# A macaron block on one core: the list schedule that orders the engines gets a searched distance per stage and group

## The edit

Durations and landing times in the model are set anew (for instance `decay` 0.6 to 0.71, `norm` of a batch 1.2 to 1.92, `up_a` and `up_b` 0.72 to 0.75, the late inputs 28 to 36). `AHEAD`, which was a zero for each of 14 groups and batches, becomes a table of some 300 numbers, one for each stage and group (for expert blocks and sets of blocks one per group), that is added to `rest` of each of its steps. `level`, used by the rule that keeps the shared PSUM bank from a deadlock, stays without it. The instructions that the engines issue are the same; their order on each engine is what follows from the schedule.

```diff
-AHEAD = (0,) * (2 * NG + B + 1)
+LATE_COST, SWAP_COST = 3, 4
+AHEAD = {
+    ('x_in', 0): -60, ('x_in', 1): 3, ('x_in', 2): 39, ('x_in', 3): 53, ('late_in',): -327, ('zero_in',): -44,
...
+    ('scan', 0): -81, ('C', 0): -681, ('read', 0): -1821, ('y_add', 0): 439, ('gate_y', 0): 153,
...
-        op("in", 0.0, ("x_in", b), lag=3.0 + 8 * (b > 0))
-    op("in", 0.0, ("late_in",), lag=28.0)
+        op("in", 0.0, ("x_in", b), lag=4.5 + (24.5 + b) * (b > 0))
+    op("in", 0.0, ("late_in",), lag=36.0)
...
-                op("ACT", 0.6, ("decay", b, s, i), ("sp_dt", b, i), b == 0 and ("a_neg",), b == 0 and ("split_lo", E - 1),
+                op("ACT", 0.71, ("decay", b, s, i), ("sp_dt", b, i), b == 0 and ("a_neg",), b == 0 and ("split_lo", E - 1),
...
+def kin(step):
+
+    stage = step[0]
+    if stage in ("stats", "rstd", "nmr", "norm"):
+        return step[:3]
+    if stage in ("load_x", "turn_x", "x_hi", "x_rest", "x_lo", "evac", "store"):
+        return stage, GROUP_OF[step[1]]
+    if stage in ("up_a", "act", "up_b", "h", "turn_h", "hT", "down"):
+        return stage, set_of(step[1])[0]
+    if stage in ("load_w", "split_hi", "split_lo"):
+        return (stage,)
+    return step[:2]
...
-    level = dict(rest)
-    for s in ops:
-        rest[s] += AHEAD[of[s]]
+def plan(ahead=AHEAD):
+
+    ops = steps()
+    then, level = distances(ops)
+    rest = {s: level[s] + ahead.get(kin(s), 0) for s in ops}
...
-                                     key=lambda o: 3 * o[0] + 4 * o[1] - rest[o[2]])
+                                     key=lambda o: LATE_COST * o[0] + SWAP_COST * o[1] - rest[o[2]])
```

More of the change, by code:

```diff
@@ L80 @@
 LOOK = 0.3
-AHEAD = (0,) * (2 * NG + B + 1)
-def plan():
-    ops, of, home = {}, {}, [2 * NG + B]
+LATE_COST, SWAP_COST = 3, 4
+AHEAD = {
+    ('x_in', 0): -60, ('x_in', 1): 3, ('x_in', 2): 39, ('x_in', 3): 53, ('late_in',): -327, ('zero_in',): -44,
+    ('w2_in',): -383, ('split_hi',): -32, ('split_lo',): 10, ('a_neg',): -129, ('conv_w',): 24,
+    ('stats', 'ffn', 0): -180, ('rstd', 'ffn', 0): 142, ('nmr', 'ffn', 0): 63, ('norm', 'ffn', 0): -58,
+    ('turn', 0): 9, ('xT', 0): -151, ('gate', 0): 19, ('score', 0): -148, ('choose', 0): 66, ('rank', 0): 410,
+    ('place', 0): 49, ('regs', 0): 394, ('scatter', 0): 40, ('weigh', 0): -392, ('gate_exp', 0): 52,
+    ('load_x', 0): 33, ('turn_x', 0): -380, ('x_hi', 0): 221, ('x_lo', 0): -913, ('up_a', 0): 930, ('act', 0): -64,
+    ('h', 0): -58, ('turn_h', 0): -1, ('hT', 0): -282, ('down', 0): -230, ('evac', 0): 83, ('gather', 0): -34,
+    ('combine', 0): -198, ('stats', 'ffn', 1): 182, ('nmr', 'ffn', 1): 168, ('norm', 'ffn', 1): 5, ('turn', 1): -13,
+    ('xT', 1): 280, ('score', 1): -62, ('rank', 1): 1273, ('place', 1): 383, ('regs', 1): 207, ('scatter', 1): 42,
+    ('weigh', 1): 304, ('gate_exp', 1): 164, ('load_x', 1): 6, ('turn_x', 1): -29, ('x_hi', 1): 41, ('up_a', 1): -28,
+    ('up_b', 1): -914, ('act', 1): -111, ('h', 1): 1, ('turn_h', 1): 2, ('hT', 1): 4, ('down', 1): -370,
+    ('evac', 1): -13, ('store', 1): -16, ('gather', 1): 75, ('combine', 1): 3, ('stats', 'ffn', 2): -423,
+    ('rstd', 'ffn', 2): 8, ('nmr', 'ffn', 2): 136, ('norm', 'ffn', 2): 140, ('turn', 2): 265, ('gate', 2): -637,
+    ('score', 2): 120, ('choose', 2): -5, ('place', 2): 3, ('regs', 2): -63, ('scatter', 2): -245, ('weigh', 2): 378,
+    ('gate_exp', 2): 415, ('load_x', 2): 219, ('turn_x', 2): -974, ('x_hi', 2): -205, ('x_lo', 2): 52,
+    ('up_a', 2): -686, ('up_b', 2): 48, ('act', 2): -136, ('h', 2): -90, ('turn_h', 2): 630, ('hT', 2): 106,
+    ('down', 2): -1220, ('evac', 2): 60, ('combine', 2): -728, ('stats', 'ffn', 3): 6, ('nmr', 'ffn', 3): -221,
+    ('turn', 3): 19, ('xT', 3): 17, ('gate', 3): 70, ('score', 3): -260, ('rank', 3): 155, ('place', 3): 54,
+    ('regs', 3): 279, ('scatter', 3): -584, ('weigh', 3): -168, ('gate_exp', 3): -94, ('load_x', 3): -11,
+    ('turn_x', 3): 7, ('x_hi', 3): -347, ('x_lo', 3): 1, ('up_a', 3): 556, ('up_b', 3): 173, ('act', 3): -799,
+    ('h', 3): 612, ('turn_h', 3): -142, ('hT', 3): -25, ('down', 3): 22, ('store', 3): 18, ('gather', 3): -74,
+    ('combine', 3): -962, ('out', 0): 45, ('out', 1): -463, ('stats', 'ffn', 4): 121, ('rstd', 'ffn', 4): 40,
+    ('nmr', 'ffn', 4): 1, ('norm', 'ffn', 4): -55, ('turn', 4): -455, ('xT', 4): -797, ('score', 4): 1,
+    ('choose', 4): 43, ('rank', 4): -22, ('place', 4): 209, ('regs', 4): -1, ('scatter', 4): 52, ('weigh', 4): 25,
+    ('gate_exp', 4): -867, ('load_x', 4): 5, ('turn_x', 4): -17, ('x_hi', 4): -507, ('up_a', 4): -577, ('up_b', 4): 6,
+    ('act', 4): -27, ('h', 4): -62, ('turn_h', 4): 184, ('hT', 4): 170, ('down', 4): -283, ('evac', 4): -4,
+    ('store', 4): 267, ('gather', 4): -1, ('combine', 4): 452, ('out', 2): -55, ('stats', 'ffn', 5): -17,
+    ('nmr', 'ffn', 5): -1, ('norm', 'ffn', 5): 92, ('turn', 5): -288, ('xT', 5): -17, ('gate', 5): -65,
+    ('score', 5): -11, ('choose', 5): 57, ('rank', 5): 123, ('place', 5): -59, ('scatter', 5): 38, ('weigh', 5): 297,
+    ('gate_exp', 5): -208, ('load_x', 5): 7, ('x_hi', 5): -47, ('x_lo', 5): -8, ('up_a', 5): -515, ('up_b', 5): 224,
+    ('act', 5): 74, ('h', 5): -81, ('turn_h', 5): -206, ('down', 5): 7, ('evac', 5): 90, ('store', 5): -259,
+    ('gather', 5): 160, ('combine', 5): -555, ('out', 3): -45, ('stats', 'mid', 0): 75, ('rstd', 'mid', 0): -12,
+    ('nmr', 'mid', 0): 1, ('norm', 'mid', 0): 280, ('turn_mid', 0): -20, ('xm', 0): 62, ('conv', 0): -31,
+    ('u', 0): 422, ('x_dbl', 0): 33, ('dt_low', 0): 74, ('bc_hi', 0): -1, ('dt_proj', 0): 169, ('dt_z', 0): 329,
+    ('sp_exp', 0): 630, ('sp_ln', 0): 97, ('sp_one', 0): -43, ('sp_mask', 0): 274, ('sp_dt', 0): 6, ('dtu', 0): 59,
+    ('y_begin', 0): 49, ('in_proj', 0): -64, ('z', 0): -97, ('B', 0): -37, ('drive', 0): -1177, ('decay', 0): -141,
+    ('scan', 0): -81, ('C', 0): -681, ('read', 0): -1821, ('y_add', 0): 439, ('gate_y', 0): 153,
+    ('out_proj', 0): -866, ('out_add', 0): 51, ('stats', 'mid', 1): 22, ('rstd', 'mid', 1): -8, ('nmr', 'mid', 1): 63,
+    ('norm', 'mid', 1): 363, ('turn_mid', 1): -219, ('xm', 1): 70, ('conv', 1): 219, ('u', 1): 45, ('x_dbl', 1): 258,
+    ('dt_low', 1): -684, ('bc_hi', 1): 229, ('bc_lo', 1): -183, ('bc', 1): -50, ('dt_proj', 1): -97, ('dt_z', 1): 35,
+    ('sp_exp', 1): 28, ('sp_ln', 1): 14, ('sp_one', 1): -925, ('sp_mask', 1): -31, ('sp_rest', 1): -88,
+    ('sp_dt', 1): 150, ('dtu', 1): 4, ('y_begin', 1): 35, ('in_proj', 1): 378, ('z', 1): -53, ('B', 1): -49,
+    ('drive', 1): 2, ('decay', 1): -1123, ('scan', 1): -733, ('C', 1): 8, ('read', 1): -512, ('y_add', 1): 87,
+    ('gate_y', 1): 2, ('out_proj', 1): 32, ('out_add', 1): 89, ('nmr', 'mid', 2): 2, ('norm', 'mid', 2): 99,
+    ('turn_mid', 2): -58, ('xm', 2): -103, ('conv', 2): -56, ('u', 2): -478, ('x_dbl', 2): 135, ('dt_low', 2): -358,
+    ('bc_hi', 2): 58, ('dt_proj', 2): 205, ('dt_z', 2): -140, ('sp_exp', 2): -380, ('sp_ln', 2): 194,
+    ('sp_mask', 2): -190, ('sp_rest', 2): 212, ('sp_dt', 2): -98, ('dtu', 2): 197, ('y_begin', 2): 211, ('B', 2): 27,
+    ('drive', 2): -4, ('decay', 2): -560, ('scan', 2): -495, ('C', 2): -7, ('read', 2): -312, ('y_add', 2): -14,
+    ('gate_y', 2): 2, ('out_proj', 2): -9, ('out_add', 2): -73, ('stats', 'mid', 3): -14, ('rstd', 'mid', 3): 88,
+    ('nmr', 'mid', 3): 146, ('norm', 'mid', 3): 67, ('turn_mid', 3): 644, ('conv', 3): 91, ('u', 3): 9,
+    ('x_dbl', 3): 9, ('dt_low', 3): -245, ('bc_hi', 3): 147, ('bc_lo', 3): -299, ('bc', 3): -13, ('dt_proj', 3): -162,
+    ('dt_z', 3): -16, ('sp_exp', 3): -939, ('sp_ln', 3): -646, ('sp_one', 3): -90, ('sp_mask', 3): 64,
+    ('sp_dt', 3): -230, ('y_begin', 3): 16, ('in_proj', 3): 214, ('z', 3): 57, ('B', 3): -1385, ('drive', 3): 106,
+    ('decay', 3): -1081, ('scan', 3): -15, ('C', 3): 153, ('read', 3): -478, ('y_add', 3): 406, ('gate_y', 3): 216,
+    ('out_proj', 3): 302, ('out_add', 3): -185,
+}
@@ L88, in op, with steps @@
+def steps():
+    ops = {}
     def op(engine, us, step, *after, lag=0.0, alone=False, table=None, holds=None, frees=False):
-        of[step] = home[0]
         ops[step] = (engine, us, [a for a in after if a], lag, alone, table, holds, frees)
     for b in range(B):
-        op("in", 0.0, ("x_in", b), lag=3.0 + 8 * (b > 0))
-    op("in", 0.0, ("late_in",), lag=28.0)
-    op("in", 0.0, ("zero_in",), lag=14.0)
-    op("in", 0.0, ("w2_in",), lag=36.0)
+        op("in", 0.0, ("x_in", b), lag=4.5 + (24.5 + b) * (b > 0))
+    op("in", 0.0, ("late_in",), lag=36.0)
+    op("in", 0.0, ("zero_in",), lag=18.0)
+    op("in", 0.0, ("w2_in",), lag=30.0)
@@ L97, in plan @@
     for e in range(E):
         op("SP", 0.1, ("load_w", e), e >= STAGING and ("split_lo", e - STAGING), e > 0 and ("load_w", e - 1),
-           lag=4.0 + 2.4 * min(e, 3))
+           lag=4.0 + 1.9 * e + (2 if e >= 4 else 0))
         op("ACT", 1.05, ("split_hi", e), ("load_w", e))
@@ L113, in plan @@
         two, one = n >= 2, n >= 1
-        home[0] = NG + B + n
         batches = range(t0 // TILES, t1 // TILES)
```

(44 more changed lines are left out.)

## The program it belongs to

```python
x = x + 0.5 * ffn(layernorm(x), gate_w, w1, w2, w3)
x = x + mamba(layernorm(x), in_proj_w, conv_w, ...)
x = x + 0.5 * ffn(layernorm(x), gate_w, w1, w2, w3)
# x: 4 x 512 x 128.  ffn: top 2 of 8 experts per token, by sparse mixer,
#   h = silu(x @ w1[e].T) * (x @ w3[e].T);  out += w_tok * (h @ w2[e].T),  F = 512
# mamba: DI = 256 channels, DS = 16 states:
#   u = silu(conv(in_proj(x)));  dt = softplus(dt_proj(x_proj(u)))
#   state = state * exp(dt * A) + dt * u * B;  y = sum over states of state * C, + u * D
#   out = (y * silu(z)) @ out_proj_w.T
```

## Baseline

| | before |
|---|---|
| device time, median of 3 | 799.54 us (799.38 to 799.58) |
| the profiled execution's own time | 798.88 us |
| span of the profile | 796.7 us |
| TensorE matmul, busy | 494.6 us (62%) |
| VectorE, busy | 563.8 us (71%) |
| ScalarE, busy | 440.3 us (55%) |
| GpSimd, busy | 321.3 us (40%) |
| granted TensorE clock, mean | 0.809 |

### Its profile

How to read it: one execution, slowest core, us unless ns; L and a number is a source line. 1 busy time by engine, 2 the same in 40 slices (tenths; PEclk the granted TensorE clock), 3 DMA queues, 4 the chain that set the end, 5 groups by cost and what they waited for, 6 DMA issues and landing times. The chain is left out here.

```text
span 796.7 us, 8988 instructions
## 1 busy us (share of the span) xinstructions
PE 494.6 (62%) x2468; PEld 351.5 (44%) x2468; DVE 563.8 (71%) x854; ACT 440.3 (55%) x635; POOL 321.3 (40%) x226
## 2 busy tenths in 40 slices
PE   1099459977659868421644742228777871789990
PEld 1078347754435556100212310017454751668980
DVE  5623325359998989999987999998977796533421
ACT  3354255687858978622348563137897860445540
POOL 1500430717452332657433359733333238530303
PEclk9999869987979999655855755559987985799996
DMA  9810120121100000001000000100000001421201
GB/s 318 317 37 14 50 66 24 60 61 47 30 4 21 14 14 14 26 10 27 1 0 1 0 17 24 53 13 1 27 14 24 14 28 36 105 65 54 73 28 49
DMA packets 41021, 35.50 MB, mean 45 GB/s; under 512 B 3976, under 2 KB 35984, under 8 KB 40976
## 3 DMA queue, kind: packets, MB, share of 16 engines
q1 hardware_dynamic: 36880, 26.54, 10.4%
q0 software_dynamic: 4096, 8.40, 3.8%
HBM read 19.72 MB, written 15.20 MB: 44 GB/s over the span
## 5 line engine op out<-in xcount | busy, mean ns | idle before, releaser
L631 POOL TENSOR_TENSOR y<-y,prod 128x1024 f32<-128x1024 f32 x64 | 153.5, 2398 | 209.8 <-DVE prod L1197 182.7
L1188 DVE TENSOR_TENSOR_SCAN state<-ring 128x512 f32<-128x512 f32 x128 | 186.0, 1486 | 4.9 <-ACT ring L780 2.7
L1124 DVE TENSOR_TENSOR h<-act,ps_b 128x512 f32<-128x512 f32 x106 | 72.6, 684 | 107.3 <-PE ps_b L846 76.9
L880 PE MATMUL ps_d<-w_sb,hT 128*128 x848 | 120.9, 287 | 18.6 <-ACT hT L700 17.5
L880 PEld LDWEIGHTS ps_d<-w_sb,hT 128*128 128x128 f32 x848 | 111.4, 198 | 38.2 <-issue 33.3
L780 ACT ACTIVATE ring<-dt,a_neg 128x512 f32<-128x512 f32 x128 | 86.2, 714 | 64.0 <-DVE state L1188 63.6
L603 POOL DMA_INDIRECT x_slots<-normed,slot x64 | 69.0, 1078 | 122.8 <-DVE slot L1083 105.9
L694 ACT ACTIVATE act<-ps_a 128x512 f32<-128x512 f32 x106 | 63.3, 597 | 69.6 <-DVE h L1124 40.2
L615 POOL DMA_INDIRECT y_got<-y_slots,slot x64 | 67.2, 1050 | 83.0 <-DMA y_slots<-y_sorted 62.5
L700 ACT ACTIVATE hT<-ps_t 128x512 f32<-128x512 f32 x106 | 63.0, 595 | 43.7 <-PE ps_t L868 43.5
L1197 DVE TENSOR_TENSOR prod<-state,ps_C 128x1024 f32<-128x1024 f32 x64 | 78.0, 1218 | 7.0 <-PE ps_C L932 3.0
(11 more groups left out here) (127 smaller groups left out, 831.2 us busy)
## 6 DMA issues: line engine op xcount, KB each, us to landing
x_sorted<-x_slots SPq DMA_DIRECT2D x22, 256.0 KB, 2.8
y_slots<-y_sorted SPq DMA_DIRECT2D x22, 256.0 KB, 2.2
ring<-w SPq DMA_DIRECT2D x8, 512.0 KB, 7.7
x_slots<-y_got SPq DMA_DIRECT2D x4, 512.0 KB, 9.3
w_sb<-w SPq DMA_DIRECT2D x8, 256.0 KB, 8.1
x_sorted<-x_slots SPq DMA_DIRECT2D x6, 192.0 KB, 2.5
y_slots<-y_sorted SPq DMA_DIRECT2D x6, 192.0 KB, 2.0
res<-x SPq DMA_DIRECT2D x4, 256.0 KB, 11.1
```

Source lines behind the costliest of these rows:

```text
L631: nc.gpsimd.tensor_tensor(y[:, :, :], y[:, :, :], prod[:, n % 2], ALU.add).then_inc(y_added, 1)
L880: last = nc.tensor.matmul(tile(ps_d, j), hT[:, f * 128:(f + 1) * 128], w2_sb[:, bass.ds(e, 1), f, :], start=(f == 0), stop=(f == FC - 1))
L1124: TT(h[:, q % 2, :], act[:, :], ps_b[q % 2][:, :], ALU.mult).then_inc(h_done, 1)
L1188: nc.vector.tensor_tensor_scan(state_sb[:, i, :], decay[:, n % RING_A, i * L:(i + 1) * L], drive[:, i, :], 0.0, ALU.mult, ALU.add).then_in ...
```

## Measured

The edit cost 1.8% of the run time.

The changed kernel took 815.07 us (median of 4 runs, 814.72 to 816.09) against 799.56 us for the kernel before on the same chip: a ratio of 1.018, 95% interval 1.0137 to 1.0223. It is slower by 1.8%, clear of the noise.

What follows compares the result with a forecast made beforehand. VectorE was taken to be nearly full through the scans, and expert blocks to set the pace behind them; 799.5 - 15 - 17 = 767.5 us, predicted as 768 us, range 745 to 791.

Steps and rivals of the forecast that it cites:

- the work of each engine doesn't change, so the change can only gain by overlapping: Whole kernel: engine work stays the same, so gains come only from overlapping the first and last regime with the middle one.
- The sum: Whole kernel: 799.5 us less 15 us at the start and 17 us behind the last scan, giving 767.5 us.
- Head: Before the first scans, 80 to 160 us: starting scans earlier wins about 30% of VectorE's 50.1 us idle, 15 us.
- Tail: Behind the last scan: 8 expert blocks moved under the scans, each saving 2.17 us, 17 us in all.
- The reason given for trust in the order: Schedule model: updated durations (slower decays and norms) bring it nearer the chip, so its order likelier holds there; no size given.
- The rival: Late transfers or table loads stall engines, TensorE's clock is 0.50 under scans; 3 us lost per batch, 812 us; slower: 0.08.
- a nearly full engine: Through the scans, 480 to 520 us: VectorE is busy 37.18 of 40 us, at 9.82 us of TensorE.

## Review

### Why the prediction was wrong

The forecast was 768 us, faster with a chance of 0.89; it took 815 us, 1.8% longer than the kernel before.

**The step that failed** is "the work of each engine doesn't change, so the change can only gain by overlapping". The instructions are the same; their durations are not. VectorE's busy time rose from 563.8 to 617.4 us, and its 128 scans from 186.0 to 249.6 us. The sum had no term for the stretch of the scans; it grew by 52.5 us, from 481.1 to 533.6.

**The main cause of the outcome** is a collision of the scans on VectorE with `y_add` on GpSimd. The new order puts `drive` of the next state ahead of `read`, so that in 43 places of 63 a scan comes directly behind `read`. `read` also releases `y_add`; that starts some 0.06 us ahead of the scan, and a pair of scans then takes 4.50 us in place of 2.34. With nothing changed but an added wait, that starts `y_add` only when the next two scans are done, the changed kernel took 756.3 us in place of 815.1, and its scans 164.6 us. With nothing but `drive` put ahead of `read` in 55 states of the old order, that kernel went from 801.6 us (on the same chip) to 834.8 us.

This is what the Trainium skill states, SBUF — State Buffer, section "Who interferes with whom": a VectorE instruction with two SBUF inputs contends with a GpSimd instruction that reads SBUF, and the order of issue decides which of them is held up. The traces agree on who contends: the scan, with both inputs in SBUF, lost 2.16 us to a `y_add` of 2.35 us, while `drive` and `read`, each with one input in PSUM, stayed at 1.21 to 1.22 us beside it. On the order they agree in most places and not in all. One scan of the changed kernel, at 530.06 us, lasted 5.34 us: `y_add` was running when it started, and `dtu` (a product for a later batch) and the next `y_add` followed on GpSimd without a gap, both begun after the scan, which ended only behind them (the row has both scans of the pair, 6.46 us).

```profile
530.06 6.46 DVE L1264 TENSOR_TENSOR_SCAN state<-ring 128x512 f32<-128x512 f32 x2
```

```profile
528.45 2.36 POOL L707 TENSOR_TENSOR y<-y,prod 128x1024 f32<-128x1024 f32 x1
530.76 1.26 POOL L698 TENSOR_TENSOR dtu<-dt,u 128x512 f32<-128x512 f32 x1
531.97 2.34 POOL L707 TENSOR_TENSOR y<-y,prod 128x1024 f32<-128x1024 f32 x1
```

**The two gains that were forecast came, in part by other ways.** Head: 15 us forecast, 6.7 us measured (the first scan at 171.4 us in place of 178.2). It was to come from the first scans passing expert blocks, but 30 blocks stand ahead of the first scan in either order; what gave the 6.7 us was not isolated. Tail: 17 us forecast, 28.6 us measured. The sum was 32 us forecast and 35.3 measured, and that they are so near is luck. The tail's mechanism was only partly right: 5 blocks were moved under the scans (25 behind the last scan in place of 30) and not 8, at a pace of 2.86 us per block 14 us; the rest lies in the start of the tail. In the old order TensorE had only the 3.75 us of the output projection between 656.4 and 680.0 us, and waited otherwise for the gated `y` and for sorted rows to land; in the new one it worked on expert blocks right behind the last scan. The stretch of the scans took back 52.5 us.

**The reason given for trust in the order was wrong.** The forecast held that durations nearer to the chip make it likelier that what the schedule found holds there. The model does know that scans and `y_add` exclude each other (`alone`), but it lets a step follow on its own engine after 0.03 us and on another after `HOP`, 0.1 us. In the times that the new schedule models, the next scan begins ahead of `y_add` in 57 of 63 places, and in 55 `y_add` starts only when both scans are done. On the chip `y_add` started at 211.09 and the scan at 211.15, and it was first in 46 of the 63 places. Being first with one scan isn't enough either: at 595.85 us the scan came 0.02 us ahead, `y_add` took 3.37 us and so waited for it, but it went ahead of the second scan, and the pair still took 4.48 us. That the search was led to this order by that rule is read from the code; no run shows it.

**The rival had the side but not the mechanism.** It named late transfers, table loads and a lower TensorE clock. The granted clock in the stretch of the scans was 0.76 against 0.75 before, ScalarE's busy time, table loads included, fell from 440.3 to 438.3 us, and for transfers TensorE waited 3.2 us and GpSimd 10.8 us in this stretch (1.9 us and nothing before), so they don't account for its 52.5 us.

**The time of stalls isn't always time to win.** In the old order the scans were stalled too, but taking 25.7 us of it away by the same added wait (`y_add` behind the next two scans) left the time at 801.2 us. The prediction took VectorE at 37.18 of 40 us busy for a nearly full engine; 36 us of its busy time in the stretch of the scans was waiting. What exactly paces the old order once the stalls are gone wasn't isolated.

**Putting one step back isn't undoing the change.** With `drive` back behind `read` in the new order the scans fell to 206.9 us, but the kernel still took 813.6 us, as TensorE stood for 155.4 us in place of 114.9 at `B`, the product that feeds the next `drive`. With `B` also moved behind `C`, the product that feeds `read`, it took 783.3 us. Which part of the change in the order came from the new distances and which from the new durations was not separated.

### What to carry to other kernels

When only the order changes, look for pairs of instructions on VectorE and GpSimd that one event releases, and ask which starts first; the second waits for the rest of the other, and in the profile that counts as busy time. Read the mean of a group beside its minimum: scans of 1986 ns on average with a median of 1218 are a stall and not work. Before an order is thrown away because it measures slower, take the collision out (here a wait on GpSimd): the rest of it was worth 45 us. The same wait in the old order was worth nothing (801.2 us), so it has to be measured in each order.

### What was not expected of the hardware

- An added semaphore wait made the kernel 58.8 us (7%) faster, with every order kept.
- `y_add`, released by `read` across engines, began 0.06 us ahead of the scan that follows `read` on its own engine (211.09 and 211.15 us).
- A scan that stood waiting did not get in between GpSimd instructions that followed each other without a gap: it lasted 5.34 us behind three of them, two of which had started after it.
- The extra time of a pair of scans follows the rest of `y_add` closely: 2.16 us directly behind `read`, 1.08 us with the 1.13 us of `drive` between. `y_add` itself hardly changes, 2.39 to 2.42 us on average whether it meets scans or not.
